# Linear attention in pieces of 64 tokens: x2 transposed earlier, the closing bank used in another order, TensorE's steps written out

### What is the reference?

```python
x = x + y                                   # y: three-tap causal convolution, then a pointwise product
q, k, v = split(x @ w_qkv); q, k = rope(q), rope(k)
q_phi, k_phi = elu(q) + 1, elu(k) + 1
num   = einsum('bthd,bthdm->bthm', q_phi, cumsum(k_phi[..., :, None] * v[..., None, :], axis=1))
denom = sum(q_phi * cumsum(k_phi, axis=1), -1)
attn  = (num / (denom + 1e-6)) @ w_o
gate  = sigmoid((x - shifted(x)) @ w_gate + b_gate)
x = x + gate * attn                          # x2 in the kernel
h = layernorm(x) * ln_g + ln_b               # z, then h and H in the kernel
logits = h @ w_moe_gate
```

### Which lines change?

On TensorE, `turn_x2` moves ahead of the second scores, `turn_spread` moves behind the second value products and waits for z of the closing sequence (which has been read out of bank 7 by then), and `turn_z` waits for the copy of the transposed reciprocals and follows `turn_k`. `weigh` waits for all its masks and states at the start and does the carried-over products first, then the value products; the third carried-over product of the first half is one of 64 columns rather than two of 32. TensorE's steps are written out, with no loop. The other engines' calls are put in another order to suit, and reading the denominators is split from inverting them.

```diff
+        def stages_written_out(steps):
+            def batch(b):
+                return b if 0 <= b < BATCHES else None
+            for s in range(BATCHES + 3):
+                steps(batch(s - 2), s % 2, batch(s), batch(s - 1), batch(s - 3))
 # GpSimd, steps
-                if b is not None:
-                    add_chunks(b, 1, 3)
                 if f is not None:
                     sum_rotated(f, 0)
                 if b is not None:
-                    add_chunks(b, 3, 5)
+                    add_chunks(b, 1, 3)
                     mask_last(b, 0)
                 if f is not None:
                     sum_rotated(f, 1)
                 if b is not None:
-                    add_chunks(b, 5, 7)
+                    add_chunks(b, 3, 7)
+                    keep_x1(b, u)
+                if c_ is not None:
+                    inverse_deviation(c_, ln2_stats, ...)
+                if b is not None:
+                    mask_last(b, 1)
                 if f is not None:
                     differences(f, u, c_)
-                if b is not None:
-                    keep_x1(b, u)
-                    mask_last(b, 1)
-                if c_ is not None:
-                    inverse_deviation(c_, ln2_stats, ...)
-                if f is not None:
                     weigh_keys(f, u)
 # TensorE, weigh
+                pe.wait_ge(state_ready, STATES * b + (2 if p == 0 else STATES))
+                pe.wait_ge(am_ready, 6 * b + 3 * p + 3)
+                pe.wait_ge(last_ready, PAIRS * b + p + 1)
                 if p == 0:
                     pe.wait_ge(den_step, 2 * b + 1)
-                else:
-                    pe.wait_ge(state_ready, STATES * b + STATES)
+                for k in range(4 * p + (p == 0), 4 * p + 4):
+                    t, half = k // 2, k % 2
+                    cols = slice(t * P + half * HALF, t * P + half * HALF + HALF)
+                    nc.tensor.matmul(PS[:, 5 + half, t * HALF:t * HALF + HALF], state[:, (k - 1) % 2, (k - 1) // 2, :],
+                                     qphi[:, u, cols], start=(k == 2), stop=False, skip_group_check=True)
                 for j in range(4):
-                    if p == 0 and j in (1, 2):
-                        pe.wait_ge(state_ready, STATES * b + j)
-                    if j == 3:
-                        pe.wait_ge(last_ready, PAIRS * b + p + 1)
-                    else:
-                        pe.wait_ge(am_ready, 6 * b + 3 * p + j + 1)
-                    if p:
-                        carried_over(4 + j)
-                    elif j < 2:
-                        carried_over(1 + j)
-                    else:
-                        carried_over(3, (j - 2) * HALF // 2, (j - 1) * HALF // 2)
...
-            def turn_spread(b):
+            def turn_spread(b, closing):
                 pe.wait_ge(spread_ready, b + 1)
-                after_previous(pe, x2_step, b, 2)
+                if closing is not None:
+                    pe.wait_ge(z_ready, closing + 1)
...
-            def turn_x2(b, next_spread):
-                if next_spread is not None:
-                    pe.wait_ge(rdT_ready, next_spread + 1)
+            def turn_x2(b):
                 pe.wait_ge(x2_step, 2 * b + 2)
...
-            def turn_z(b):
+            def turn_z(b, weighed):
                 pe.wait_ge(z_ready, b + 1)
+                if weighed is not None:
+                    pe.wait_ge(rdT_ready, weighed + 1)
 # TensorE, steps
                     turn_xn(n)
+                if c_ is not None:
+                    turn_x2(c_)
                 if b is not None:
-                    turn_spread(b)
                     scores(b, u, 1, f)
-                if c_ is not None:
-                    turn_x2(c_, b)
                 if n is not None:
                     pointwise(n)
                 if b is not None:
                     weigh(b, u, 1)
+                    turn_spread(b, c_)
                 if f is not None:
                     turn_k(f, 1 - u)
+                if c_ is not None:
+                    turn_z(c_, b)
                 if n is not None:
                     project(n, u, "q", 0)
-                if c_ is not None:
-                    turn_z(c_)
...
-            stages(pe, steps)
+            stages_written_out(steps)
 # ScalarE, steps
                     raw_scores(b, 0)
-                if f is not None:
-                    exps(f, 1)
                 if n is not None:
                     normalise(n)
                 if f is not None:
                     copy_v(f, 1 - u)
+                    exps(f, 1)
                 if b is not None:
                     spread_out(b)
                 if n is not None:
                     copy_xnT(n)
                 if b is not None:
-                    copy_rdT(b)
                     raw_scores(b, 1)
+                if c_ is not None:
+                    normalise2(c_)
                 if n is not None:
                     copy_x1(n, u)
+                if b is not None:
+                    copy_rdT(b)
                 if f is not None:
                     copy_k(f)
                 if c_ is not None:
-                    normalise2(c_)
                     scale_h(c_)
                     copy_logits(c_)
 # VectorE
+            def read_denominators(b):
+                dve.wait_ge(den_psum, b + 1)
+                after_previous(dve, spread_ready, b)
+                nc.vector.tensor_scalar(den[:, 0, :], PS[:, 6, DEN:DEN + CT * HEADS], 1e-6, None, ALU.add).then_inc(den_step, 1)
+
             def invert(b):
-                dve.wait_ge(den_psum, b + 1)
-                nc.vector.tensor_scalar(den[:, 0, :], PS[:, 6, DEN:DEN + CT * HEADS], 1e-6, None, ALU.add).then_inc(den_step, 1)
                 dve.wait_ge(den_step, 2 * b + 1)
                 nc.vector.reciprocal(den[:, 1, :], den[:, 0, :]).then_inc(den_step, 1)
 # VectorE, steps
                     stats(n)
+                if f is not None:
+                    rotate(f, 0)
                 if b is not None:
                     mask_chunks(b)
                 if f is not None:
-                    rotate(f, 0)
-                if c_ is not None:
-                    divide(c_)
-                if f is not None:
                     rotate(f, 1)
                 if b is not None:
+                    read_denominators(b)
                     mask_scores(b, 0)
                 if f is not None:
                     phi(f, 1 - u, 0, qphi)
+                if c_ is not None:
+                    close(c_)
                 if b is not None:
                     invert(b)
                 if c_ is not None:
-                    close(c_)
+                    stats2(c_)
                 if f is not None:
                     phi(f, 1 - u, 1, kphi)
+                if c_ is not None:
+                    residual2(c_)
                 if b is not None:
                     mask_scores(b, 1)
-                if c_ is not None:
-                    stats2(c_)
-                    residual2(c_)
                 if f is not None:
                     prefix(f, 1 - u)
+                if b is not None:
+                    divide(b)
```

More of the change, by code:

```diff
@@ L403, in steps @@
                 if b is not None:
-                    add_chunks(b, 5, 7)
+                    add_chunks(b, 3, 7)
+                    keep_x1(b, u)
+                if c_ is not None:
+                    inverse_deviation(c_, ln2_stats, mv2, ve2, ve2_done, rstd2, rstd2_ready, shift2, shift2_ready, z_ready, negated2)
+                if b is not None:
+                    mask_last(b, 1)
                 if f is not None:
                     differences(f, u, c_)
-                if b is not None:
-                    keep_x1(b, u)
-                    mask_last(b, 1)
-                if c_ is not None:
-                    inverse_deviation(c_, ln2_stats, mv2, ve2, ve2_done, rstd2, rstd2_ready, shift2, shift2_ready, z_ready, negated2)
-                if f is not None:
                     weigh_keys(f, u)
@@ L523, in weigh @@
                                                       vm[rows, u, t, j, 32 * g:32 * g + 32], am[rows, j, at:at + HALF],
-                                                      start=(t == 0 and j == 0 and half == 0), stop=(j == 3), skip_group_check=True)
+                                                      start=False, stop=(j == 3), skip_group_check=True)
                     mm.then_inc(am_used, 1)
```

### Where does the old version spend its time?

The page is one execution under the profiler, slowest core; times in us unless marked ns, Lnnn a source line. Parts: engine busy times, 40 slices in busy tenths (PEclk is TensorE's granted clock), DMA queues, the critical chain, the costliest instruction groups (busy, mean ns, idle before and its releaser), DMA issues. The chain is left out here.

```text
span 1520.6 us, 41515 instructions
## 1 busy us (share of the span) xinstructions
PE 1296.6 (85%) x14564; PEld 1016.2 (67%) x14564; DVE 945.4 (62%) x3214; ACT 838.6 (55%) x1735; POOL 748.6 (49%) x971
## 2 busy tenths in 40 slices
PE   3889889988988779999999998388489999829998
PEld 1566666656656558787777776277357777629997
DVE  3465566656564368898989898377557777622222
ACT  2234344343433278888888886165356677615554
POOL 3455555545554202535353535233466888435666
PEclk8778888788787589999999999599889999959999
DMA  1101100100101032121212140367511112159782
GB/s 62 37 23 36 33 24 31 37 23 24 31 30 44 2 87 56 42 64 42 62 42 62 42 91 15 106 196 199 169 28 46 63 56 54 45 188 324 261 264 78
DMA packets 70910, 118.59 MB, mean 78 GB/s; under 512 B 9746, under 2 KB 36635, under 8 KB 70768
## 3 DMA queue, kind: packets, MB, share of 16 engines
q1 hardware_dynamic: 58736, 93.46, 20.8%
q0 software_dynamic: 9856, 21.52, 4.5%
q10 hardware_dynamic: 2176, 1.61, 0.4%
HBM read 79.31 MB, written 29.88 MB: 72 GB/s over the span
## 5 line engine op out<-in xcount | busy, mean ns | idle before, releaser
L1191 DVE TENSOR_TENSOR m_Sl<-m_S,m_Sh 128x512 fp32r<-128x512 f32 x256 | 191.6, 758 | 38.1 <-ACT m_S L1108 36.0
L1103 ACT ACTIVATE m_Sh<-PS,W 128x512 fp32r<-128x512 f32 x256 | 177.6, 694 | 60.2 <-PE PS L1028 46.3
L1108 ACT ACTIVATE m_S<-PS,W 128x512 f32<-128x512 f32 x256 | 175.9, 687 | 2.0 <-DVE m_Sl L1191 1.2
L1491 POOL DMA_INDIRECT rows<-r_row,r_posi x128 | 140.6, 1099 | 34.8 <-issue 34.3
L795 DVE TENSOR_TENSOR am<-PS,C 128x512 f32<-128x512 f32 x96 | 60.4, 684 | 102.8 <-PE PS L485 102.5
L1725 PEld LDWEIGHTS PS<-f_wt,f_hid 128*128 128x128 f32 x960 | 121.3, 194 | 4.4
L1725 PE MATMUL PS<-f_wt,f_hid 128*128 128x128 f32 x960 | 121.6, 277 | 0.0
L1026 PE MATMUL PS<-m_HH,m_w1h 128*128 128x512 f32 x256 | 107.8, 421 | 16.0 <-ACT m_S L1108 11.4
L1714 PE MATMUL PS<-f_xT,f_wt 128*128 128x256 f32 x480 | 121.1, 390 | 0.0
L997 POOL TENSOR_TENSOR m_oe<-m_oe 128x512 f32<-128x512 f32 x48 | 68.5, 1427 | 85.3 <-DVE m_oe L1172 84.8
L1040 PE MATMUL PS<-m_Sh,m_w2h 128*128 128x512 f32 x256 | 100.0, 391 | 1.1 <-DVE m_oe L1172 1.1
(11 more groups left out here) (237 smaller groups left out, 3296.6 us busy)
## 6 DMA issues: line engine op xcount, KB each, us to landing
f_wt<-wr SPq DMA_DIRECT2D x40, 578.0 KB, 3.9
f_row<-rows SPq DMA_DIRECT2D x40, 260.0 KB, 2.8
f_wt<-wr SPq DMA_DIRECT2D x40, 256.0 KB, 2.8
m_gb<-gates SPq DMA_DIRECT2D x8, 1024.0 KB, 7.9
m_raw<-gates SPq DMA_DIRECT2D x8, 1024.0 KB, 7.9
f_row<-rows SPq DMA_DIRECT2D x40, 132.0 KB, 2.1
mid<-f_res SPq DMA_DIRECT2D x20, 256.0 KB, 3.3
X<-x SPq DMA_DIRECT2D x16, 256.0 KB, 2.8
```

Of the source, the lines that this page charges most:

```text
L1103: nc.scalar.activation(Sh[:, n % 4, :], PS[:, n % 3, :], ACT.Silu, bias=w("b1")[:, n:n + 1]).then_inc(sh_ready, 1)
L1108: nc.scalar.activation(S[:, n % 3, :], PS[:, n % 3, :], ACT.Silu, bias=w("b1")[:, n:n + 1]).then_inc(s_ready, 1)
L1191: nc.vector.tensor_tensor(Sl[:, n % 4, :], S[:, n % 3, :], Sh[:, n % 4, :].bitcast(F32), ALU.subtract).then_inc(sl_ready, 1)
L1491: nc.gpsimd.indirect_dma_start(out=self.rows, out_offset=bass.IndirectOffsetOnAxis(ap=self.posi[:, u, t:t + 1], axis=0), in_=self.row[:, u ...
```

### How long did it take before?

| what | value |
|---|---|
| median of 3 runs | 1530.65 us (1530.11 to 1537.76) |
| profiled execution: its time / its span | 1522.4 us / 1520.6 us |
| TensorE busy, share of the span | 1296.6 us, 85% |
| VectorE / ScalarE / GpSimd busy | 945.4 / 838.6 / 748.6 us |
| mean granted TensorE clock | 0.887 of full |
| front stage | up to about 520 us of the span |

### What was expected?

TensorE was taken to bound the front stage. Per step 2.1 us of waits and 5.2 us of clock made 7.3 us, 4 us kept; over about 15 steps 60 us, so 1470 us, range 1430 to 1512.

### Did it help?

Change in run time: -3.5%.

The changed kernel takes 1478.23 us (median of 9 runs, 1470.97 to 1484.52) against 1530.38 us for the kernel before, a ratio of 0.9647 (95% interval 0.9621 to 0.9672): 52 us less. The profiled execution has a span of 1470.0 us, against 1520.6 us; that of the kernel before took 1522.4 us, 8 us under its median, so some differences between profiles come out smaller than those between medians. From the start of the span to the last gate product it is 471.16 us instead of 519.43 us; what comes behind is 998.8 us instead of 1001.2 us, so nearly all of the gain lies in the front stage.

A forecast was written before the change was run, and what follows sets the result against it.

The forecast's parts named there:

- The waits for z and H go: TensorE's front stage: the new order removes waits of 1.23 us for z and 0.45 us for H per step.
- The clock gives back more than the waits: TensorE's front stage: full clock would give back 5.2 us per step, against 2.1 us of waits including the loop's turn.
- the 5.2 us that were at stake: Front stage, per step: 10.4 us of 28.9 run at half clock, of which full clock would give back 5.2 us.
- New waits of 1 to 2 us per step for masks, statistics and the spread copy: Front stage: value products wait for all masks, VectorE's second masks come later, z's transposes await the spread copy; 1 to 2 us.
- the sum: Front stage, per step: waits 2.1 us plus clock 5.2 us put 7.3 us at stake, of which 4 us stay as gain.
- The loop's turn at 0.89/2 us per step: TensorE's loop: 0.89 us of issue at its turn every second step, removed by written-out steps.
- The carried-over product, not priced: TensorE's value products: one carried-over product per batch goes too, with no size given.
- the forecast left 1.3 to 2.3 us for it: Front stage, per step: some half clock survives, unsized by itself; with 1 to 2 us new waits, 4 of 7.3 us stay.

### Why was the prediction right, and which step failed?

**Main cause.** The gain of 52 us (1530.38 to 1478.23 us) comes first from the new order of the closing bank, with the other engines' calls that go with it: put alone into the kernel before, it took 1491.48 us against 1529.93 us, 38 us less. Writing out TensorE's steps is the second cause: alone it took 1506.18 us against 1532.67 us, 26 us less, and putting the loop back into the changed kernel cost 15 us. The two account for the whole gain: together, without the grouped value products, they took 1468.02 us against 1529.93 us, 62 us less, close to the sum of 38 and 26 us. The grouped value products brought nothing measurable: the ratio to the kernel before is 0.9622 (0.9552 to 0.9693) without them and 0.9647 (0.9621 to 0.9672) with them. Which of the moves within the new order counts most was not separated.

**The waits for z and H go: right.** They were 15.9 and 5.9 us in 13 steps; with the new order both are gone, and 4.4 us for the spread copy stand in their place. Delaying z by 3.28 us per step in the changed kernel left the time at 1476.57 us: the new order has slack for z.

**The clock gives back more than the waits: right.** In 13 steps TensorE's busy time fell by 38.2 us and its idle time by 4.7 us; the clock rose from 0.82 to 0.90, which is 141 us at half clock against 70 us and worth an estimated 36 us, or 2.7 us per step of the 5.2 us that were at stake. That idle time in the waits for z and H takes the clock down was tested in the kernel before: products that nothing reads, put into those waits, raised the clock to 0.87, and the time fell by 12 us to 1517.53 us though TensorE had more to do. In 9 of the 13 steps of the kernel before a stretch at half clock begins within about 1 us of the end of the wait for H. The Trainium skill says in "TensorE: Matmul & The Clock Gate", section "What's actually happening", that the chip passes all or half of the array's clock pulses by how busy the array has been; this case's traces agree, with the 128x512 projection at 1.02 or 2.05 us. The sum of the idle time does not set the clock, though: TensorE stood idle for 10.5% of the 13 steps in the kernel before, 10.4% in the changed kernel with the loop and 10.5% in the changed kernel, at clocks of 0.82, 0.85 and 0.90. Why some waits cost more clock than others was not separated.

**New waits of 1 to 2 us per step for masks, statistics and the spread copy: this step failed.** The waits named came to 6.7 us in 13 steps, 0.5 us per step: 4.4 us for the spread copy, 2.1 us for VectorE's first masks, 0.2 us for GpSimd, and none for the second masks. Two kinds that the forecast does not name came beside them. The first scores waited 5.8 us, 0.4 us per step, for VectorE's masks of the chunk products, which the new order puts behind the next sequence's statistics and a rotation. The larger kind are waits inside a block of small products, which the profile calls issue and where TensorE waits for no semaphore: 23.6 us, 1.8 us per step, against 6.7 us, 0.5 us per step, in the kernel before; the sum had no term for them. All new waits together are 2.3 us per step, above the 1 to 2 us forecast, and more than half of that is of the kind left out. A higher clock alone does not bring them: with the grouped value products taken out of the changed kernel they are 9.0 us, at a clock of 0.89 against 0.90. In the changed kernel 13 of the 14 stretches at half clock in these steps begin in a wait of these kinds or within 2.4 us of its end, as in this timeline of TensorE:

```profile
178.72 1.02 PE L548 MATMUL PS<-delta,W 128*128 128x512 f32 x2
180.59 1.26 PE L489 MATMUL PS<-qr,kr 8*64 8x64 f32 x99 [0.84 <-issue]
183.85 0.73 PE L489 MATMUL PS<-qr,kr 8*64 8x64 f32 x29 [2.01 <-issue]
184.51 1.89 PE L531 MATMUL PS<-C,prod 128*128 128x16 f32 x8
186.24 2.06 PE L553 MATMUL PS<-attn,W 128*128 128x512 f32 x2
```

The 128x512 gate product ahead of the two waits takes 1.02 us, the output projection of the same shape behind them 2.06 us. The first wait ends 0.10 us after VectorE's masks of the chunk products; the second stands in the middle of one block of scores, where TensorE waits for no semaphore.

**The loop's turn at 0.89/2 us per step: right in kind, too small.** The turn whose 0.89 us went into the sum was the shortest of five, whose mean is 1.3 us, and the clock behind it was counted only in common with that of the other waits. Writing out alone was worth 26 us, 1.7 us for each of 16 batches. Its 13 steps are 15.2 us shorter in the profile, of which 7.0 us are idle time and 8.2 us busy time. In the changed kernel the loop put back left the idle time where it was (37.8 us against 36.4 us) but took the clock from 0.90 to 0.85, and the busy time from 312.1 to 326.8 us. The Trainium skill's page "Runtime: NRT & Kernel Launch", section "Instruction fetch mechanics", says that a taken branch out of the pages at hand stalls the engine until the target is fetched; the turn's waits of 0.89 to 2.33 us, gone with the loop, agree.

**The carried-over product, not priced.** With the grouped value products TensorE is busy 9.4 us less in 13 steps than with those of before, but its issue waits are 31.5 us rather than 16.6 us, and all of that difference stands inside blocks of products, so the time doesn't fall.

**The sum.** 4 us per step over 15 steps made 60 us; measured were 3.3 us over 13 steps (391.42 to 348.57 us) and 52 us in all. The waits that were to go went: those for z, H and the loop's turn were 2.2 us per step, where the sum had 2.1. What was to be lost again was sized low on both sides: new waits of 2.3 us per step rather than 1 to 2, and 70 us still at half clock in 13 steps, which cost 2.7 us per step, where the forecast left 1.3 to 2.3 us for it. Part of that was made up by what the sum did not hold: other waits of TensorE for VectorE and ScalarE, 5.4 us in 13 steps, went too, and the grouped products cut busy time. That the time came out within 8 us of the forecast is in part luck.

### What carries over to other kernels?

A short wait of TensorE is to be priced with what runs slowly behind it: here 38 of the 43 us saved in 13 steps were busy time and 5 us idle time. So an order that brings a late operand earlier, off TensorE's path, can be worth more than the length of the wait. Look at each wait that a profile calls issue: at the head of a block, see whether another engine's instruction ended just before it; inside a block of many small products, expect that work saved there can come back as waiting.

### What was not expected of the hardware?

The issue waits inside a block of products go with the fetching of instructions. In the changed kernel's 13 steps each of the 21 ends 2.3 to 2.9 us after a packet of the instruction queue (q8) has started; 40 of the 61 packets there have no such wait behind them. In the kernel before, all nine of them and the five waits at the loop's turn end 2.3 to 3.1 us after such a packet. The DMA view of the changed kernel around the wait that ends at 292.64 us (40 slices of 0.15 us from 288 us; queues below) holds one packet:

```profile
GB/s 0 0 0 0 0 0 0 0 0 0 0 0 0 0 0 109 0 0 0 0 0 0 0 0 0 0 0 0 0 0 0 0 0 0 0 0 0 0 0 0
DMA packets 1, 0.02 MB, mean 3 GB/s; under 512 B 0, under 2 KB 0, under 8 KB 0
q8 instruction: 1, 0.02, 1.0%
```

```profile
289.32 1.40 PE L489 MATMUL PS<-qr,kr 8*64 8x64 f32 x107 [0.81 <-issue]
292.64 0.69 PE L489 MATMUL PS<-qr,kr 8*64 8x64 f32 x21 [1.92 <-issue]
```

The packet of the instruction queue stands at 290.3 us, and TensorE goes on 2.3 us later; around the wait that ends at 183.85 us the only packet, of the same queue, stands 2.4 us ahead of that end. That the engine had run out of instructions is thus likely, but no run tried it, and why the fetch starts so late stays open. The Trainium skill, in "Runtime: NRT & Kernel Launch", "Instruction fetch mechanics", calls the cost of crossing from one block of instructions to the next mostly hidden; if these waits are that crossing, this stage doesn't bear it out, with 23.6 us of them in 348.57 us.
